# Gate and up products by Strassen's scheme over pairs of token tiles, with the down part as a phase of its own

### Which function is being tuned?

```python
h = _layernorm(x) * (1 + ca) + sa
x = x + ga * attention(h, Wq, Wk, Wv, Wo)          # causal, rotary
h = _layernorm(x) * (1 + cb) + sb
gate, up = split(einsum('bsh,oh->bso', h, w_gate_up), 2)   # w_gate_up is 4096 x 512
x = x + gb * einsum('bsi,hi->bsh', silu(gate) * up, w_down) # w_down is 512 x 2048
```

### What was edited?

The gate and up products of two tiles of tokens are taken together as a product of two by two blocks: the weights' block rows are gate and up, their block columns the two halves of the model width (256 each), and the block columns of the other operand the two tiles. Strassen's scheme in Winograd's form makes the four results with seven block products in place of eight. Each block product is 6 matmuls (three passes, two slices of 128) of 512 columns, over one block of 128 inner columns. Sums of weight blocks are made by VectorE for each inner block (four operations of 128x256), sums of row blocks once for each pair of tiles. Some of the sums of products are taken in PSUM by going on in a bank; in between ScalarE copies the bank out ("snapshot"), and VectorE adds the snapshot to another bank. Weights are loaded, summed and split again for each pair of tiles. All 16 inner blocks of `silu(gate) * up` are kept in SBUF, and the down products of the pair (8 banks, 24 matmuls for each inner block) follow when all gate and up products are done. The buffer for the context in merge is single in place of double.

```diff
-        ct_in = [sb(f"ct_in{u}", [P, NG, TILE]) for u in range(2)]
+        ct_in = top.v_out
...
+                    pe.wait_ge(y_done, NT * SUB + 1)
+                    feed.product(pe, 0, 0, 1, banks, True)
+                    pe.wait_ge(y_done, NT * SUB + 2)
+                    feed.product(pe, 0, 0, 2, banks, True)
+                    feed.product(pe, 0, 0, 6, banks, True)
+                    pe.wait_ge(y_done, NT * SUB + 3)
+                    feed.product(pe, 0, 0, 5, banks, True)
+                    feed.product(pe, 0, 0, 7, banks, True)
                 turn(i, u)
-            def first_products(bank):
-                m, side = divmod(bank, 2)
-                pe.wait_ge(y_done, NT * SUB + bank + 1)
-                feed.gate_up(gu[m][:, side], feed.first_gu, 0, side, m)
             tiles(pe, tile)
-            first_products(3)
+            pe.wait_ge(y_done, NT * SUB + 4)
+            feed.product(pe, 0, 1, 1, banks, True)
+            feed.product(pe, 0, 0, 4, banks, True)
...
+            def split_and_load(i, u):
+                split(i, u)
+                act.wait_ge(ct_lo_done, i * 2 + u + 1)
+                load(*after(i, u))
...
+            act.wait_ge(x1_stored[0], B * DMA)
+            act.wait_ge(xn_done, (NT - 1) * SUB)
+            for part in range(3):
+                feed.snapshot(act, 0, 0, part, banks, True)
+            for group in range(4):
+                feed.weight_hi(act, 0, 1, group, sums_place[:, 1], True)
...
+    order = []
+    for j in range(NJ + 1):
+        for which, of in ((1, j), (4, j - 1), (2, j), (3, j - 1), (6, j), (5, j), (7, j)):
+            if 0 <= of < NJ and (which in (3, 4) or of == j):
+                order.append((which, of))
+    return order
...
+    OPERANDS = {1: (0, 0, 0), 2: (1, 1, 1), 6: (3, 4, 0), 5: (2, 3, 2), 7: (4, 5, 0), 4: (6, 6, 0), 3: (5, 2, 2)}
...
+        nc.vector.tensor_tensor(to[:, 0], a21, a22, ALU.add).then_inc(self.summed, 1)
+        nc.vector.tensor_tensor(to[:, 2], a11, a21, ALU.subtract).then_inc(self.summed, 1)
+        dve.wait_ge(self.summed, n + 1)
+        nc.vector.tensor_tensor(to[:, 1], to[:, 0], a11, ALU.subtract).then_inc(self.summed, 1)
+        dve.wait_ge(self.summed, n + 3)
+        nc.vector.tensor_tensor(to[:, 3], a12, to[:, 1], ALU.subtract).then_inc(self.summed, 1)
...
+    def product(self, pe, b, j, which, banks, first):
+        w_at, rows_at, bank = self.OPERANDS[which]
...
+        n = b * NJ + j + 1
+        if which == 6:
+            pe.wait_ge(self.snapped[0], n)
+        elif which == 7:
+            pe.wait_ge(self.snapped[1], n)
+        elif which == 4:
+            pe.wait_ge(self.snapped[2], n)
+        elif which == 3:
+            pe.wait_ge(self.up2_done, n)
+        for step in range(6):
+            (ws, hs), k = PASSES[step // 2], step % 2
+            last = self.nc.tensor.matmul(banks[:, j % 2 * 3 + bank], self.w[j % 2][ws][:, w_at, k], self.rows[hs][:, rows_at, k],
+                                         start=which in (1, 2, 5) and step == 0, stop=step == 5, skip_group_check=True)
+        last.then_inc(self.product_done, 1)
+    def snapshot(self, act, b, j, part, banks, first):
+        to = (self.hidden[:, j, 0], self.hidden[:, j, 1], self.third[:, j % 2])[part]
+        act.wait_ge(self.product_done, self.products(b, (1, 6, 7)[part], j))
+        self.nc.scalar.activation(to, banks[:, j % 2 * 3], ACT.Copy).then_inc(self.snapped[part], 1)
...
+            def pair(b, first, last):
+                order = feed.ORDER[:-2]
+                if first:
+                    order = order[order.index((4, 0)) + 1:]
+                for which, j in order:
+                    product(b, j, which, first)
+                project_down(b, 0, (6, 7), first)
+                product(b, NJ - 1, 4, first)
+                project_down(b, 0, (0, 1), first)
+                product(b, NJ - 1, 3, first)
+                project_down(b, 0, (2, 4, 3, 5), first)
+                for j in range(1, NJ):
+                    project_down(b, j, range(SUBS), first)
...
+            def hidden_hi(b, j, first):
+                act.wait_ge(up1_done, b * NJ + j + 1)
+                act.wait_ge(hid2_done, b * NJ + j + 1)
+                if not (first and j < 2):
+                    act.wait_ge(down_done, (b * NJ + j - 1) * SUBS)
+                nc.scalar.activation(hid_s[j % 2][0][:], hidden[:, j], ACT.Copy).then_inc(hid_hi_done, 1)
...
+            def pair(b, first, last):
+                for j in range(NJ):
+                    begun = first and j == 0
+                    if not begun:
+                        snapshot(b, j, 0, first)
+                    if j == NJ - 1:
+                        hidden_hi(b, 0, first)
+                        down_hi(b, 0, first)
+                    elif not begun:
+                        feed.weight_hi(act, b, j + 1, 0, sums[:], first)
+                    silu1(b, j)
+                    if j > 0:
+                        silu2(b, j - 1)
+                    if not begun:
+                        snapshot(b, j, 1, first)
+                        if j < NJ - 1:
+                            feed.weight_hi(act, b, j + 1, 1, sums[:], first)
+                        snapshot(b, j, 2, first)
+                        if j < NJ - 1:
+                            for group in (2, 3):
+                                feed.weight_hi(act, b, j + 1, group, sums[:], first)
+                silu2(b, NJ - 1)
+                for j in range(1, NJ):
+                    hidden_hi(b, j, first)
+                    down_hi(b, j, first)
...
+            def gate_first(b, j):
+                dve.wait_ge(feed.snapped[0], b * NJ + j + 1)
+                dve.wait_ge(feed.product_done, feed.products(b, 2, j))
+                nc.vector.tensor_tensor(hidden[:, j, 0], banks[:, j % 2 * 3 + 1], hidden[:, j, 0], ALU.add).then_inc(gate1, 1)
...
+            def up_second(b, j):
+                dve.wait_ge(feed.snapped[2], b * NJ + j + 1)
+                nc.vector.tensor_tensor(third[:, j % 2], banks[:, j % 2 * 3 + 2], third[:, j % 2], ALU.add).then_inc(up2, 1)
...
+            def pair(b, first, last):
+                for j in range(NJ + 1):
+                    if j >= 2:
+                        hidden_second(b, j - 2)
+                    if j >= 1:
+                        up_second(b, j - 1)
+                        hidden_first(b, j - 1)
+                    if j < NJ - 1 and not (first and j == 0):
+                        feed.weight_sums(dve, b, j + 1, sums[:], first)
+                    if j == NJ - 1:
+                        hidden_lo(b, 0)
+                    if j < NJ:
+                        gate_first(b, j)
+                    if j >= 1:
+                        gate_second(b, j - 1)
+                hidden_second(b, NJ - 1)
+                for j in range(1, NJ):
+                    hidden_lo(b, j)
...
+            def pair(b, first, last):
+                for j in range(NJ):
+                    if j < NJ - 1 and not (first and j == 0):
+                        for group in range(4):
+                            if not first and j == 0:
+                                residual(b - 1, (2 * group, 2 * group + 1))
+                            feed.weight_lo(pool, b, j + 1, group, sums[:], first)
```

More of the change, by code:

```diff
@@ L1155, in merge @@
         half_set = sem("half_set")
-        ct_loaded = [sem(f"ct_loaded{u}") for u in range(2)]
+        ct_loaded = sem("ct_loaded")
         x_loaded = [sem(f"x_loaded{u}") for u in range(2)]
@@ L1380, in feed_items @@
[L1380 to L1385, removed]
-class Feed:
[L1393 to L1403, removed]
+                    split_and_load(i, u)
@@ L1418, in __init__ @@
[L1418 to L1437, removed]
@@ L1470, in split_lo @@
[L1470 to L1482, removed]
-            last = self.nc.tensor.matmul(to, w[ws][:, at, side, k, m * P:(m + 1) * P], self.h[hs][:, k],
-                                         start=(step == 0), stop=(step == 3 * KT - 1))
-        return last
@@ new lines, in __init__ @@
+        self.buf = sb("raw", [P, 2, 2, TILE])
+        self.w = [None, None]
+        for n in (1, 0):
+            self.w[n] = [sb(f"w{n}{part}", [P, 7, 2, P], F32R) for part in "hl"]
+        self.rows = [sb(f"rows_{part}", [P, 7, 2, TILE], F32R) for part in "hl"]
+        self.rows_in, self.w_in = sem("rows_in"), [sem(f"w_in{n}") for n in range(2)]
+        self.summed, self.w_hi_done, self.w_lo_done = sem("summed"), sem("w_hi"), sem("w_lo")
+        self.combined, self.rows_hi_done, self.rows_lo_done = sem("combined"), sem("rows_hi"), sem("rows_lo")
@@ new lines, in __init__, with products, raw_weights @@
+        self.product_done = sem("product")
+        self.snapped = [sem(f"snapped{part}") for part in range(3)]
+        self.gate2_seen, self.up2_done = sem("gate2"), sem("up2")
+        self.gate1_done = sem("gate1")
+    def products(self, b, which, j):
+        return b * self.PRODUCTS + self.COUNT[which, j]
```

(196 more changed lines are left out.)

382 lines of the change are left out of this document (221 added, 161 removed).

### What does the profiler show before the change?

How to read it: one execution, slowest core, us unless ns; L and a number is a source line. 1 busy time by engine, 2 the same in 40 slices (tenths; PEclk the granted TensorE clock), 3 DMA queues, 4 the chain that set the end, 5 groups by cost and what they waited for, 6 DMA issues and landing times. The chain is left out here.

```text
span 2207.4 us, 30979 instructions
## 1 busy us (share of the span) xinstructions
PE 2102.2 (95%) x11060; PEld 1541.3 (70%) x11060; DVE 996.1 (45%) x1571; ACT 713.8 (32%) x1312; POOL 762.3 (35%) x473
## 2 busy tenths in 40 slices
PE   6999986799999999998879999999999999999998
PEld 4888864355555555545768888888888888888886
DVE  6575744577777777766971121212212121221211
ACT  2222212455555655572213221222222222222211
POOL 4565541243443434445645321211212112121211
PEclk9999997899999999999989999999999999999999
DMA  7545659877868868323874221211202012120210
GB/s 281 197 154 189 146 165 159 131 108 97 120 95 117 115 94 111 78 97 115 276 239 127 77 91 39 76 43 52 76 29 99 29 48 80 30 98 29 90 38 19
DMA packets 127510, 234.82 MB, mean 106 GB/s; under 512 B 9616, under 2 KB 43696, under 8 KB 126384
## 3 DMA queue, kind: packets, MB, share of 16 engines
q1 hardware_dynamic: 120944, 222.98, 42.4%
q10 hardware_dynamic: 6464, 10.52, 1.4%
HBM read 157.43 MB, written 75.51 MB: 106 GB/s over the span
## 5 line engine op out<-in xcount | busy, mean ns | idle before, releaser
L1644 DVE TENSOR_TENSOR mlp_hid<-gu,mlp_sg 128x512 f32<-128x512 f32 x128 | 88.4, 692 | 785.8 <-ACT mlp_sg L1609 785.8
L1047 ACT ACTIVATE attend_probs<-attend_trans 128x512 f32<-128x512 f32 (+3 forms) x768 | 335.9, 492 | 281.6 <-PE attend_trans L890 278.7
L1609 ACT ACTIVATE mlp_sg<-gu 128x512 f32<-128x512 f32 x128 | 76.6, 599 | 576.5 <-PE gu L1483 563.2
L130 DVE TENSOR_REDUCE top_maxima<-attend_score 128x1 f32<-128x384 f32 (+3 forms) x330 | 196.4, 632 | 106.1 <-PE attend_score L121 105.9
L1483 PE MATMUL gu<-feed_hh,mlp_wg_h 128*128 128x512 f32 x768 | 208.3, 393 | 0.0
L1483 PE MATMUL gu<-feed_hh,mlp_wg_l 128*128 128x512 f32 x768 | 207.1, 392 | 0.0
L1483 PE MATMUL gu<-feed_hl,mlp_wg_h 128*128 128x512 f32 x768 | 206.3, 390 | 0.0
L1477 POOL TENSOR_TENSOR mlp_wd1l<-feed_raw,mlp_wd1h 128x1024 fp32r<-128x1024 f32 x32 | 77.9, 2435 | 310.8 <-ACT mlp_wd1h L1468 309.7
L1089 POOL TENSOR_SCALAR_AFFINE_SELECT attend_probs<-attend_probs 128x512 f32<-128x512 f32 x128 | 81.5, 637 | 293.1 <-ACT attend_probs L1047 293.1
L130 DVE TENSOR_REDUCE top_first<-attend_score 128x1 f32<-128x512 f32 x240 | 155.3, 684 | 34.5 <-PE attend_score L115 33.9
L1477 POOL TENSOR_TENSOR mlp_wd0l<-feed_raw,mlp_wd0h 128x1024 fp32r<-128x1024 f32 x32 | 77.9, 2435 | 259.7 <-ACT mlp_wd0h L1468 259.7
(11 more groups left out here) (191 smaller groups left out, 3971.3 us busy)
## 6 DMA issues: line engine op xcount, KB each, us to landing
feed_raw<-w_downT SPq DMA_DIRECT2D x63, 512.0 KB, 3.7
project_xt<-x SPq DMA_DIRECT2D x8, 1024.0 KB, 5.9
q_hi<-project_r_hi SPq DMA_DIRECT2D x16, 512.0 KB, 2.8
q_lo<-project_r_lo SPq DMA_DIRECT2D x16, 512.0 KB, 3.7
k_hi<-project_r_hi SPq DMA_DIRECT2D x16, 512.0 KB, 2.8
k_lo<-project_r_lo SPq DMA_DIRECT2D x16, 512.0 KB, 3.7
v<-top_v_out SPq DMA_DIRECT2D x32, 256.0 KB, 3.8
attend_vs<-v SPq DMA_DIRECT2D x16, 512.0 KB, 24.7
```

Of the source, the lines that this page charges most:

```text
L130: self.nc.vector.reduce_max(to, scored, AX.X).then_inc(self.unit_read, 1)
L1047: nc.scalar.activation(probs[s % BUFS][:, i, off:], trans[:, (s * HG + i) % RING, off:], ACT.Exp, scale=SCALE).then_inc(exp_done, 1)
L1609: nc.scalar.activation(sg[m][:], gu[m][:, 0], ACT.Silu).then_inc(sg_done, 1)
L1644: nc.vector.tensor_tensor(hid[m][:], gu[m][:, 1], sg[m][:], ALU.mult).then_inc(hid_done, 1)
```

### How fast was the old version?

| | us |
|---|---|
| median of 3 runs (lowest, highest) | 2205.19 (2198.23, 2208.78) |
| the profiled execution's own time | 2209.18 |
| its span | 2207.4 |
| TensorE matmul busy | 2102.2 (95%), 11060 matmuls |
| VectorE busy | 996.1 (45%) |
| ScalarE busy | 713.8 (32%) |
| GpSimd busy | 762.3 (35%) |
| DMA, mean over the span | 106 GB/s |

### What did the forecast say?

TensorE, never idle in the MLP, was taken to bound the kernel. Sum: 2205 - 87 + 12 + 8 + 12 + 5 + 10 + 3 = 2168 us; likeliest 2166, range 2132 to 2204.

### Did it help?

The kernel now needs 1.6% less time.

| | us |
|---|---|
| median of 4 runs after (lowest, highest) | 2174.66 (2167.89, 2177.90) |
| median of 4 runs before | 2206.99 (2198.23, 2210.95) |
| ratio after to before, 95% interval | 0.984 (0.9817 to 0.9862) |
| the profiled execution's own time, its span | 2173.55, 2171.8 |

The account below looks back on a forecast made before the run.

Parts of the forecast that it names:

- The matmuls, 87 us less: In the MLP, gate and up matmuls fall from 3072 to 2688; 384 x 0.228 = 87 us leave the critical path.
- A stall of 0.2 us in each of 64 blocks, 12 us: In gate/up blocks, a 5.7 us chain before product 7 against 5.5 us of products stalls TensorE, 12 us in all.
- Waits between gate/up and down, 4 x 2 us: Between phases TensorE waits about 2 us, four times, for the last Silu, multiply and split: 8 us.
- Pair starts, 3 x 4 us: When a pair begins, GpSimd's eight residual adds delay low parts and so VectorE's sums for block 2: 12 us.
- Merge, 5 + 10 us: In merge, 5 us of products ahead of the last turn, and 10 us from GpSimd's added low parts and context load.
- the MLP's start, 3 us: At the start of the MLP, 3 us were added to the time.
- The single context buffer sets its load behind them: In merge's last three tiles, the context load waits behind GpSimd's 25 us more of low parts: 10 us.
- Product 6 waits for snapshots that wait for the last normalization: In merge, this wait puts about 5 us of products ahead of the last turn.
- The clock: In the MLP, matmuls were taken to start each 0.228 us at full clock; no cost for a slower clock was counted.
- the 38 forecast: The 38 us forecast for the transitions: between phases 8, pair starts 12, merge 5 and 10, the MLP's start 3.
- The case named for a slower kernel: Snapshot and VectorE chain over a microsecond too long in each block: 83 us more, about 2239 us; chance of slower 0.08.

### Why was the prediction right, and where it was not?

The time forecast was 2166 us, in a range of 2132 to 2204, with 0.82 on faster; 2174.66 was measured, a ratio of 0.984 (0.9817 to 0.9862). The cause of the gain is that TensorE sets the pace of the MLP and has 384 of 4608 matmuls less: 384 x 0.227 = 87.2 us. With the matmuls of an eighth product put back in each block the kernel took 2239.7 us, 1.2% more than the kernel before on the same chip. The cause that only 32 of the 87 us arrived is at the seams of the new order, not in its blocks: in the profiled runs new waits cost 29.3 us, slower matmuls at the half clock 15.5, and the MLP's later start 12.7. Term by term (a pair is two tiles of tokens, a block 128 inner columns of it with its seven products):

- **The matmuls, 87 us less.** Right. The steps themselves also got a little shorter (before 7.6 us over 0.227 in all at full clock, after 1.4), which the sum had not.
- **A stall of 0.2 us in each of 64 blocks, 12 us.** Wrong: no stall at all within the pairs. The stall was to come in front of product 7, which waits for ScalarE's snapshot of its bank. The chain multiply, sums, two adds, two Silus, snapshot was put at 5.7 us with every operation at its full duration and a hand-over behind each. It takes 4.8 us (from the multiply's start at 1262.07 to the snapshot's end at 1266.89), because operations of one engine follow each other closer than their durations: adds of 0.69 us start 0.60 apart, and sums of 0.41 start 0.33 to 0.45 apart (the first of the four, beside a GpSimd split, took 0.73). The danger was real: with one more VectorE addition per block, 0.53 us more, nearly every block waited 0.3 us and the kernel took 2197.59 us (0.9937 of before).
- **Waits between gate/up and down, 4 x 2 us.** Right in size: 4 x 2.3 to 2.4 us. The path began with the last Silu and multiply, as said, but what ended last was GpSimd's low part of the second down weights, whose ScalarE part stood behind them. With that part moved ahead of the last Silu, together with the other edits, the waits fell to 1.1 to 1.2 us.
- **Pair starts, 3 x 4 us.** The size was near (4.9, 4.1 + 1.5, 4.9 us), the mechanism half of it: GpSimd's eight residual adds between the low parts of the next weights were to hold VectorE's sums for the next block. They do: the sums stood 4.37 us for the low parts at the second pair's start. But when they were spread so that nothing queued behind them, the waits came to 18 us and the kernel to 2171.93. Only with the adds also kept out of the time of the sums, and spread over one block more, did the waits go but for one of 3.0 us, and the kernel took 2149.43 us (0.9709 of before).
- **Merge, 5 + 10 us, and the MLP's start, 3 us.** The size came, 17.8 us for 18: the first MLP matmul is 12.7 us later, and the waits behind the last turn (the transposing of the last tile) are 7.4 us in place of 2.3: 4.2 at the end of merge, and 3.2 for a snapshot behind sums that stood 2.94 us for the load of their weights. That is in part luck: GpSimd's added low parts, which the prediction counted, did the harm, but not by the two paths it named. "The single context buffer sets its load behind them": the output products of the last tile start within 0.5 us of where they did. "Product 6 waits for snapshots that wait for the last normalization", which was to put products ahead of the last turn: product 6 had no wait, the snapshots need only the tile before the last, and the last turn stood 0.45 us for the normalizing and for no product. What held the first MLP product was GpSimd, busy without a gap from 1138.56 to 1150.68 on four residual adds (4.95 us), two row splits (5.81) and the weight split that the product needs (1.44); the product started at 1150.78. In the kernel before, VectorE had made the low parts for that product, and it started at 1138.09. Of these splits' 7.25 us about 1.2 are contention, as such splits took 2.40 and 1.26 us elsewhere; the rest is work. What held the last turn was VectorE: four sums that took 6.9 us beside the splits (1.6 alone) stand ahead of the last tile's statistics, and its normalizing took 4.84 us (1.91 before). Reordering the last tile alone took the kernel to 2168.46 us and let the first product and the last turn come 3 us earlier.
- **The clock: not in the sum.** In the kernel before, a stretch of the MLP had a granted clock of 1.00, and the prediction kept it there. At the end of eight of the ten waits over 2 us the clock fell to 1.2 GHz from 2.4, for 3.4 or 6.8 us, and there two matmuls took 0.85 us instead of 0.45; behind the other two, and what made them different was not found, it stayed full until the next wait. That cost 17.0 us after, 1.5 before. It went with the waits: 10.2 us where the adds were kept apart.

The stall that did not come (12 us) and the shorter steps (6) set off the clock (15) and 4 us more at the seams and the later start than the 38 forecast; that the total came within 9 us is in part luck. The case named for a slower kernel, a chain over a microsecond too long in each block, did not come.

On this contention the Trainium skill, page "SBUF — State Buffer", section "Who interferes with whom", says: a VectorE instruction with two SBUF inputs contends with a GpSimd instruction that reads SBUF, and the later one waits until the first is done. The traces agree: a sum of two SBUF operands took 1.50 us beside GpSimd adds of 1.45 and 0.41 without, while VectorE multiplies with one input in a PSUM bank took 0.69 us all 19 times that they lay beside such adds. By the same section an operation in a two-port mode contends too, which would fit the normalizing with its one SBUF input (4.84 us beside splits, 7.98 where the last tile was reordered, 1.91 alone); no run here tells its mode.

### What carries over to other kernels?

Cutting TensorE's work by a factor pays where TensorE is never idle, but check the price at each seam of the new order, and allow for the half clock behind most waits: here 29 us of new waits, together with the gap before the MLP, brought 15 us of slower matmuls. Count the chain between two dependent products by start-to-start distances, and compare it with the products in between, not with the engines' busy shares; 0.2 us of room was enough, and 0.5 us of added work stalled nearly every block. When work moves to VectorE and GpSimd together, look where their SBUF operations coincide: a queue that is only spread out can lose as contention what it gains in order.

### What did the runs show of the hardware?

- Four 128x256 float32 sums on VectorE took 1.6 us alone, 5.1 us beside GpSimd adds of 128x512 and 6.9 us beside two row splits of 128x1024 and a weight split of 128x512: a sum took about as long as the GpSimd operation beside it (1.50 by 1.45, 2.56 by 2.9, 1.48 by 1.44 us), not its own 0.41. Four 128x512 operations with scalar operands took 1.91 us alone and 7.98 beside splits.
- The same 128x128 by 128x512 matmuls stepped at 0.2267 us in the gate and up products after and at about 0.229 before, at full clock in both. What makes the difference was not tried.
- Where the loop over pairs goes round, VectorE had no work for 2.44 us (2.48 in the changed kernel) and the profile shows nothing that it waited for; the two pair starts where the loop does not go round had no such gap. That the loop is the cause was not tried.
